# A linear-attention layer and its feed-forward layer on eight cores: the prefix in 32 steps of 512 tokens instead of 16 of 1024

**Profile.** The page is one execution under the profiler, slowest core; times in us unless marked ns, Lnnn a source line. Parts: engine busy times, 40 slices in busy tenths (PEclk is TensorE's granted clock), DMA queues, the critical chain, the costliest instruction groups (busy, mean ns, idle before and its releaser), DMA issues.

```text
span 452.1 us, 7250 instructions; the slowest of 8 cores (450.6 to 452.1 us)
## 1 busy us (share of the span) xinstructions
PE 431.5 (95%) x2284; PEld 207.9 (46%) x2284; DVE 292.7 (65%) x483; ACT 167.9 (37%) x182; POOL 211.2 (47%) x242
## 2 busy tenths in 40 slices
PE   6399999999999999997999999999999999999996
PEld 2365444544444444433445444444444444444443
DVE  0847655375556888985876756666666666764776
ACT  1686644454543733431415324032142141222240
POOL 0881101166566435683366553454553454656210
PEclk9599999999999999998999999999999999999999
DMA  7999921546564735340110211202124112111114
GB/s 203 226 213 192 223 94 49 146 150 146 208 163 164 237 97 184 129 122 25 49 57 37 94 49 47 93 14 83 46 93 141 46 49 93 41 55 54 41 48 186
DMA packets 15957, 49.58 MB, mean 110 GB/s; under 512 B 2202, under 2 KB 2202, under 8 KB 15920
## 3 DMA queue, kind: packets, MB, share of 16 engines
q1 hardware_dynamic: 9072, 31.51, 20.1%
q0 software_dynamic: 6272, 15.52, 15.6%
q10 hardware_dynamic: 576, 2.10, 1.7%
HBM read 47.32 MB, written 8.39 MB: 123 GB/s over the span
## 4 chain that ended last, share of the span: by engine, by line
PE 90%; DVE 3%; issue 2%; DMA 2%; ACT 2%; POOL 0%; DVEq 0%; SPq 0%; ACTq 0%; POOLq 0%
PE PS L359 56%; PE PS L488 13%; PE PS L508 12%; PE PS L327 3%; DMA XT<-x_pre 2%; PE PS L351 2%; PE PS L343 2%; PE PS L452 1%; ACT lnc L782 1%; PE PS L469 1%; ACT lnT L790 1%; DVE bn L585 0%; DVE bn L586 0%; DVE KP L735 0%; DVE X L684 0%
## 5 line engine op out<-in xcount | busy, mean ns | idle before, releaser
L359 PE MATMUL PS<-lnT,WV 128*128 128x512 bf16 x496 | 115.0, 379 | 0.3 <-DVE KP L735 0.3
L359 PE MATMUL PS<-lnT,WK 128*128 128x512 bf16 x496 | 115.1, 379 | 0.0
L816 ACT ACTIVATE TH<-PS 128x512 f32<-128x512 f32 x32 | 19.1, 598 | 167.1 <-PE PS L359 167.1
L359 PEld LDWEIGHTS PS<-lnT,WK 128*128 128x128 bf16 x496 | 47.7, 98 | 59.8 <-issue 3.8
L359 PEld LDWEIGHTS PS<-lnT,WV 128*128 128x128 bf16 x496 | 47.9, 98 | 55.7 <-issue 0.7
L359 PE MATMUL PS<-lnT,WR 128*128 128x512 bf16 x256 | 60.5, 379 | 0.0
L488 PE MATMUL PS<-WO,yT 128*128 128x512 bf16 x256 | 59.4, 386 | 0.1
L508 PE MATMUL PS<-WF,ln2T 128*128 128x512 bf16 x256 | 57.7, 379 | 0.0
L911 POOL TENSOR_TENSOR rs<-ve,kconst 128x1 f32<-128x1 f32 x32 | 19.7, 617 | 74.4 <-DVE ve L590 74.3
L782 ACT ACTIVATE lnc<-XT,nb,rs 128x1024 bf16<-128x1024 f32 x27 | 33.5, 1239 | 38.8 <-POOL nb L914 38.8
L934 POOL TENSOR_TENSOR SQ<-SQ,iota 128x512 f32<-128x512 f32 x28 | 45.8, 1637 | 4.0
(11 more groups left out here) (101 smaller groups left out, 483.0 us busy)
## 6 DMA issues: line engine op xcount, KB each, us to landing
XT<-x_own SPq DMA_DIRECT2D x18, 512.0 KB, 4.9
XR<-x_own SPq DMA_DIRECT2D x14, 512.0 KB, 3.3
out<-X SPq DMA_DIRECT2D x14, 512.0 KB, 2.7
XT<-x_pre SPq DMA_DIRECT2D x10, 512.0 KB, 8.9
X<-WfT POOLq DMA_DIRECT2D x8, 512.0 KB, 4.5
WK<-WkT POOLq DMA_DIRECT2D x8, 256.0 KB, 13.4
WV<-WvT POOLq DMA_DIRECT2D x8, 256.0 KB, 15.0
WR<-WrT POOLq DMA_DIRECT2D x8, 256.0 KB, 5.2
```

Source lines behind the costliest of these rows:

```text
L359: ins = e.matmul(psum, W[:, m * 1024 + kc * 128: m * 1024 + (kc + 1) * 128], lnT[:, o:o + 512], start=(kc == 0), stop=(kc == 7))
```

**Old kernel.**

- time, median of 3 runs: 454.1 us (453.86 to 454.28)
- profiled execution: its own time: 453.68 us
- its span on the slowest core: 452.1 us
- TensorE (PE) busy: 431.5 us, 95%
- VectorE (DVE) busy: 292.7 us, 65%
- GpSimd (POOL) busy: 211.2 us, 47%
- ScalarE (ACT) busy: 167.9 us, 37%
- mean granted TensorE clock, core 7: 0.985

**Computes.**

```python
# x: (4, 4096, 1024); LN is a layernorm without weights
h  = LN(x)
r, k, v = sigmoid(h @ Wr.T), h @ Wk.T, h @ Wv.T
scale = exp(t * log(sigmoid(decay)))              # t: token index
state = cumsum(k * v / clip(scale, 1e-10), axis=time) * scale
x1 = x + rmsnorm(r * state) * ln_w @ Wo.T
h2 = LN(x1)
out = x1 + h2 @ W.T + b + h2 @ (up_aux @ lora_up @ lora_down @ down_aux).T
```

**Patch.** The prefix now has 32 steps of 512 tokens: all eight `m` on chunks 0 to 3, then all eight on chunks 4 to 7, and so on. The first projections need four chunks, and each step of the first eight needs a new pair of weight tiles. Chunks 0 and 1 are loaded in two halves on two queues, ahead of the identity and the constants; the first K tile is issued before any wait; chunks 4 to 7 are loaded after K tiles 1 to 4 have landed. There are 28 dummy products (`zeros`) before the first transposes and 5 after each of the first two. VectorE evacuates chunks 2 and 3. In the own part, the statistics and norms of the last eight chunks (24 to 31) move from own steps 0, 2, .. 14 to own steps 8, 10, .. 22, with the loads behind them.

```diff
-NP, NO, NG = 16, 32, 16
+NP, NO, NG = 32, 32, 16
...
+        norm_step = {4: 1, 5: 2, 6: 4, 7: 5}
+        for c in range(8, 24):
+            norm_step[c] = 8 + (c - 8) // 2 * 3 + c % 2
...
-            return 24 + i // 2 if i < 16 and i % 2 == 1 else None
+            return 20 + i // 2 if 8 < i < 24 and i % 2 == 1 else None
...  (sync_program)
+            for c in range(2):
+                e.dma_start(out=x_tile(c)[0:64], in_=x_pre[c * 128:c * 128 + 64, :]
+                            ).then_inc(x_sem(c)[0], 16)
+            e.dma_start(out=ident[:], in_=id_h).then_inc(d_id, 16)
             e.dma_start(out=cst[:], in_=cst_h).then_inc(d_cst, 16)
-            x_load(0)
-            e.dma_start(out=ident[:], in_=id_h).then_inc(d_id, 16)
             x_load(2)
-            e.wait_ge(d_x[0], 16)
-            x_load(4)
-            e.wait_ge(d_x[2], 16)
-            x_load(6)
+            for c in range(4, 8):
+                e.wait_ge(d_wk[c - 3], 16)
+                x_load(c)
...  (tensor_program)
-            for _ in range(24):
-                e.matmul(bank(0), warm[:, 0:128], warm[:], start=True, stop=True)
+            zeros(28)
             turn(0)
+            zeros(5)
             turn(1)
+            zeros(5)
             turn(2)
...
+                proj(bank(n % 2), WK, m, q).then_inc(p_k, 1)
+                if turn_of(n) is not None:
+                    turn(turn_of(n))
                 if n < 8:
                     e.wait_ge(d_wv[m], 16)
+                e.wait_ge(v_uv, n - 1)
+                proj(bank(2 + n % 2), WV, m, q).then_inc(p_v, 1)
...  (own steps)
                     g = (b - 1) * 4 + m // 2
                     if g >= 1:
                         turn_second(g - 1)
-                    squares(g)
-                    out_proj(g)
-                    if g >= 1:
+                        squares(g)
+                        out_proj(g)
                         ffn(g - 1)
+                    else:
+                        out_proj(g)
+                        squares(g)
...  (vector_program, prefix step n)
-                e.scalar_tensor_tensor(KP[:], ET[n % 2][:], cE[:, m:m + 1],
-                                       bank(2 * (n % 2), 2), ALU.min, ALU.mult
+                e.scalar_tensor_tensor(kp_own(n), e_own(n), cE[:, m:m + 1],
+                                       bank(n % 2), ALU.min, ALU.mult
                                        ).then_inc(v_uk, 1)
-                stats(8 + n)
+                if n >= 8 and norm_of(n) is not None:
+                    stats(norm_of(n))
...
+                if n < 8 and norm_of(n) is not None:
+                    stats(norm_of(n))
...  (own steps)
-                if b <= 1 and m % 2 == 0:
-                    stats(24 + i // 2)
+                if 1 <= b <= 2 and m % 2 == 0:
+                    stats(20 + i // 2)
...  (gpsimd_program)
-            e.wait_ge(d_x[0], 16)
             weights(WK, Wk_h, 0, d_wk)
+            e.iota(iota[:], pattern=[[1, 512]], base=0, channel_multiplier=0, ...
+            e.wait_ge(d_x[0], 32)
             weights(WV, Wv_h, 0, d_wv)
             rsqrt_first(0)
             weights(WK, Wk_h, 1, d_wk)
             rsqrt_first(1)
             weights(WV, Wv_h, 1, d_wv)
             rsqrt_first(2)
-            for m in range(2, 7):
-                rsqrt_first(m + 1)
+            weights(WK, Wk_h, 2, d_wk)
+            rsqrt_first(3)
+            weights(WV, Wv_h, 2, d_wv)
+            for m in range(3, 8):
                 weights(WK, Wk_h, m, d_wk)
                 weights(WV, Wv_h, m, d_wv)
```

More of the change, by code:

```diff
@@ L69, in build_nc @@
         TH = [sb(f"TH{k}", [128, 512], F32) for k in range(2)]
-        iota = sb("iota", [128, 1024], F32)
+        iota = sb("iota", [128, 512], F32)
         bb = sb("bb", [128, D], F32)
         SQ = [sb(f"SQ{k}", [128, 512], F32) for k in range(2)]
+        sq1 = sb("sq1", [128, 512], F32)
         ones = sb("ones", [128, 1], F32)
@@ L82, in build_nc @@
         tb = sb("tb", [128, 4], F32)
-        bpre = sb("bpre", [128, 16], F32)
+        bpre = sb("bpre", [128, 32], F32)
         bown = sb("bown", [128, 32], F32)
-        acc = sb("acc", [128, 16], F32)
+        acc = sb("acc", [128, 32], F32)
         carry = sb("carry", [128, 8], F32)
@@ L130, in build_nc @@
         v_sq = sem("v_sq")
-        v_uk, v_uv = sem("v_uk"), sem("v_uv")
+        v_uk, v_uv, v_ev = sem("v_uk"), sem("v_uv"), sem("v_ev")
         v_car = sem("v_car")
@@ L178, in x_sem @@
             if c < 8:
-                return d_x[c], 16
-            return d_x[(c - 8) % 3], 16 * ((c - 8) // 3 + 2)
+                return d_x[c], 32 if c < 2 else 16
+            k = (c - 8) % 3
+            return d_x[k], 16 * ((c - 8) // 3 + (3 if k < 2 else 2))
         def lnc_of(c):
@@ L185, in turn_bank, with norm_of, turn_of, wait_turned @@
         def turn_bank(c):
-            k = (1, 5, 3, 7)[c % 4] if c < 8 else 6 + c % 2 if c < 23 else 1
+            k = 4 + c % 4 if c < 8 else 4 + c % 2 if c < 23 else 1
             return bank(k).bitcast(BF16)
-        def turns_of(n):
-            return {3: (8, 9), 4: (10,), 5: (11,), 6: (12,), 7: (13, 14), 8: (15,),
-                    }.get(n, (7 + n,) if n > 8 else ())
+        norm_step = {4: 1, 5: 2, 6: 4, 7: 5}
+        for c in range(8, 24):
+            norm_step[c] = 8 + (c - 8) // 2 * 3 + c % 2
+        def norm_of(n):
+            return next((c for c in norm_step if norm_step[c] == n), None)
+        def turn_of(n):
+            return next((c for c in norm_step if norm_step[c] + 2 == n and c < 23), None)
+        def wait_turned(e, c):
+            if c in (2, 3):
+                e.wait_ge(v_ev, c - 1)
+            else:
+                e.wait_ge(a_ev, c + 1 if c < 2 else c - 1)
         def own_chunk(i):
@@ L248, in x_next @@
             def x_next(c):
-                e.wait_ge(a_ap, c - 3 if c < 11 else c - 2)
+                e.wait_ge(a_ap, 8 if c < 11 else c - 2)
                 x_load(c)
@@ L270, in store @@
                             ).then_inc(st_sem(g), 16)
+            for c in range(2):
+                e.dma_start(out=x_tile(c)[0:64], in_=x_pre[c * 128:c * 128 + 64, :]
+                            ).then_inc(x_sem(c)[0], 16)
+            e.dma_start(out=ident[:], in_=id_h).then_inc(d_id, 16)
             e.dma_start(out=cst[:], in_=cst_h).then_inc(d_cst, 16)
-            x_load(0)
-            e.dma_start(out=ident[:], in_=id_h).then_inc(d_id, 16)
             x_load(2)
-            e.wait_ge(d_x[0], 16)
-            x_load(4)
-            e.wait_ge(d_x[2], 16)
-            x_load(6)
-            for c in range(8, 28):
+            for c in range(4, 8):
+                e.wait_ge(d_wk[c - 3], 16)
+                x_load(c)
+            for c in range(8, 27):
                 x_next(c)
             residual(0)
-            x_next(28)
             residual(1)
-            for c in range(29, 32):
-                x_next(c)
+            x_next(27)
             for g in range(12):
                 residual(g + 2)
+                if g < 4:
+                    x_next(28 + g)
                 if g >= 1:
@@ L309, in block_ready @@
             def block_ready(q):
-                e.wait_ge(a_ev, 4 * q + 4)
+                wait_turned(e, 4 * q + 3)
             def turn(c):
@@ L315, in turn @@
                     e.wait_ge(d_id, 16)
[L316 to L320, removed]
+                if 4 <= c < 10:
+                    wait_turned(e, c - 4)
+                elif 10 <= c < 23:
+                    wait_turned(e, c - 2)
                 elif c == 23:
-                    e.wait_ge(v_uk, 16)
-                else:
-                    e.wait_ge(a_ev, c)
+                    e.wait_ge(v_uk, NP)
+                elif c >= 24:
+                    wait_turned(e, c - 1)
                 for k in range(8):
@@ L338, in turn_second @@
                 else:
-                    e.wait_ge(a_ev, 32)
+                    wait_turned(e, 31)
                     e.wait_ge(a_ev2, g)
@@ L362, in proj, with zeros @@
                 return ins
[L364 to L368, removed]
+            def zeros(count):
+                for _ in range(count):
+                    e.matmul(bank(7), warm[:, 0:128], warm[:], start=True, stop=True)
             e.wait_ge(v_kc, 3)
-            for _ in range(24):
-                e.matmul(bank(0), warm[:, 0:128], warm[:], start=True, stop=True)
+            zeros(28)
             turn(0)
+            zeros(5)
             turn(1)
+            zeros(5)
             turn(2)
-            e.wait_ge(a_ev, 2)
+            wait_turned(e, 1)
             e.wait_ge(d_wk[0], 16)
@@ L395, in tensor_program @@
[L395 to L403, removed]
+            proj_half(bank(3), WV, 1, 0, 0)
+            wait_turned(e, 3)
+            proj_half(bank(0), WK, 0, 0, 1).then_inc(p_k, 1)
@@ L404, in tensor_program @@
+            proj_half(bank(2), WV, 0, 0, 1).then_inc(p_v, 1)
+            proj_half(bank(1), WK, 1, 0, 1).then_inc(p_k, 1)
```

(141 more changed lines are left out.)

32 lines of the change are left out of this document (5 added, 27 removed).

**Outcome.** New time over old: 1.0032, so close to no change.

The change makes the kernel slower by 0.3%: 455.93 us against 454.28 us, medians of ten runs each (ratio 1.0032, 95% interval 1.002 to 1.0045). The profiled execution is the quickest of the ten, 454.40 us, so its spans show the loss at its smallest.

The account below looks back on a forecast made before the run. TensorE was taken to bound the kernel nearly everywhere, 95% busy. 5 us from the start plus 2 us from the later wait made 7 us, from 454.1 to 447.1 us, range 443.0 to 451.5.

Parts of the forecast that it names:

- the start: Start through eighth step: weights from 2 us, last landing near 45, eighth step ending 48 to 50 us; 5 us earlier.
- The rest of the prefix: Prefix after the eighth step: same TensorE work; smaller VectorE and ScalarE steps cost a few us that stay hidden.
- the rival named in the prediction: First eight steps: late weights stop TensorE, clock halves, end at 56 us, 2.2 us not won, 456 us; slower 0.08.
- the later wait: Own block 0: TensorE's 2.2 us wait before the squares, which should go as four statistics leave VectorE.
- The own part: Own block 0: four statistics fewer on VectorE remove the 2.2 us wait before the squares; counted as 2 us.

**Why the prediction was wrong: the order inside the start and GpSimd's other work.**

It forecast 447.1 us, 7 us faster; the kernel takes 455.9 us, 1.65 us slower. The step that failed is the start, priced at minus 5 us: the eighth step was to end at 48 to 50 us instead of 53.8 and ended at 54.7 us in the mean, 0.7 us later than the kernel before had done as many products. The rest of the prefix was called the same work with its costs hidden, and was not; it lost another 1.8 us in the mean of the cores.

**The main cause.** The first K tile, let go at 1.6 us, makes chunk 2 late, and the scaling of the WO tiles on GpSimd makes later norms late; together they turn the prefix part of the change into a loss of 4.4 us, if its two parts simply add up, while the part in the own steps gains 2.8. The split comes from the own part alone on the kernel before: 451.5 us, against 455.9 for the whole change and 454.3 before. Each fault was removed alone with one edit of the changed kernel: with the first K tile again behind chunk 0 it took about 452.4 us (ratio to before 0.9947, three executions), with the scaling of WO behind each pair of norms 452.7 us (0.9964). With the WO edit and the first K and V tiles behind chunk 1 it took 450.7 us. So without these two faults the new prefix is worth about 1 us more than the old one (0.9 by the medians, 1.4 by the ratios 0.9914 and 0.9945, whose intervals touch), not 5.

**The start.** The prediction took weight loads that start at 2 instead of 11 us as pure gain: the last tile would land near 45 us, and the eighth step end near 50. It had added up the work of the DMA engines and not asked in which order it is needed. The last V tile landed at 47 to 52 us, 1.7 to 5 us before its product started, and on seven of eight cores TensorE waited for no weight tile at all: the weights did not set the pace. What did was the first product. Eight steps are 27.7 us of products by the prediction's own figure, so an end near 49 us needs a first product near 20 us or earlier, and it came at 21.3 to 22.6 us. The ungated K tile shares the engines with the first four chunks. Between 6 and 9 us, on core 2, its queue held 47.8% of them and the chunks' queues moved 0.47 MB; with that tile issued behind chunk 0 they moved 0.73 MB. Chunk 2's statistics started at 15.8 to 17.1 us; with the tile behind chunk 0 at 12.2 to 13.3 us, and in the kernel before at 13.2 to 14.8. The Trainium skill, "DMA: Bandwidth & Descriptors", section "Issuing engines are not separate DMA queues", says that DMAs started by ScalarE, SyncE or GpSimd run on the same 16 engines and interleave. The trace agrees, with these shares.

The late chunk did more than hold its own work. GpSimd issues K tile 2 behind the norm of chunk 2, at 19.0 to 20.2 us, where before it was issued at 18.2 to 19.9. The DMA engines were busy for 0.68 and 0.77 of the time from 15 to 20 and from 20 to 25 us on core 5, and the head start in weights was gone before it counted. TensorE stood 2 to 5 us for chunk 2 and then ran its first products at half clock (the 1.2 GHz level), 1.87 us for eight of 256 columns that take 1.04 at full clock. That is no new cost: the kernel before ran its first products so too, 1.91 us for eight. The first product started at 21.3 to 22.6 us, 1.6 us later in the mean than before (19.4 to 21.6).

With the K tile behind chunk 0, or both first tiles behind chunk 1, the first product came at 17.0 to 18.8 us and the eighth step ended at 51.3 us in the mean. So even a start without the fault is worth 2.7 us there (54.0 before), about half of the 5 forecast. The other parts of the new start (the halved loads, the dummy products, the copies moved to VectorE) were not varied alone.

Two things that look like the cause are not shown to be it. TensorE's own order (chunk 2 turned ahead of the first products), changed alone, gives nothing: with those products first the kernel took 456.2 us, since ScalarE's order has the norm of chunk 2 ahead of the copy they need. The copy did stand behind that norm, which itself waited 4.56 us for chunk 2. The Trainium skill, "PSUM — Partial Sum Buffer", section "Engine vs sequencer instructions", calls the queues of ScalarE, VectorE and GpSimd strict FIFO. The trace agrees. Whether the late chunk would do no harm with both engines' orders changed is open. And the rival named in the prediction, TensorE stopping ahead of each of the first eight steps for weights so that they end at 56 us and the kernel takes 456, came near both numbers by luck: in the profile only one core of eight waits for weight tiles, 2.3 us, and the 2.2 us of the later wait, which that rival left unwon, were won.

**The prefix after the start.** The prediction called it the same TensorE work with a few us on VectorE and ScalarE that stay hidden, and passed over GpSimd, which was 47% busy. Norms came evenly before, one chunk per step of 6.9 us. Now they come in pairs, two chunks 3.5 us apart and then a gap, and GpSimd's program still has 2.85 us of scaling a WO tile, and a wait of up to 3.0 us for that tile, between the two. With the wait that is more than 3.5 us, so the second chunk is late and TensorE waits 0.2 to 2.0 us a core between 100 and 154 us. With the scaling behind the pair these waits are 0 and the kernel takes 452.7 us, 3.2 less. That is more than any core's wait in the one profile. The mean of the cores falls by 1.9 us, and the slowest core comes nearer to the mean, from 2.8 to 1.5 us above it (medians over the executions): the waits differ from core to core and run to run, and the slowest core counts.

**The own part** was forecast at minus 2 us and is worth 2.8 (1.6 to 3.4 by the interval). TensorE's wait for the WF tile (the feed-forward weights) went as said. What the prediction did not have is the clock: on six of eight cores that wait was followed by 3.4 us at half clock, and sixteen output products took 5.2 us instead of 3.6. A norm's wait of 1.1 us stands in its place, and no core shows half clock after it.

**The range** was too narrow for a start in which the engines' orders and the DMA engines' load both change: 443 to 451.5 us left out every outcome in which the start gives nothing.

**What to carry to other kernels.**

Before a load is let go early, ask which data the first result needs last, and what shares the DMA engines with it: one tile of weights too early moved that data by 3 to 4 us and the whole kernel by over 3. When work is regrouped (one item per long step becomes two in three short steps), check the shortest distance between two items on every engine in the path, also on the engine that is half idle, against the longest thing its program has between them. And where the metric is the slowest of eight cores, a new wait that differs by core costs its worst case.

**What was not expected of the hardware.**

- One 256 KB weight tile, about 1.8 us of all 16 engines by the totals before the change, moved the statistics of chunk 2 by 3 to 4 us (15.8 to 17.1 us against 12.2 to 13.3). The total moved from 4 to 17 us is the same with and without the gate, 2.71 MB on core 3 of the changed kernel and 2.74 MB on core 2 of the one with that tile behind chunk 0; the order differs. Why it is twice the tile's own time stays open.
- A wait of 2.2 us in mid-kernel was followed by 3.4 us at half clock on six of eight cores, and on none of eight after a wait of 1.1 us at the same place. The length of the wait does not decide alone: with the first K and V tiles behind chunk 1, one core kept the full clock after a wait of 2.96 us for chunk 4, while three cores fell to half after 2.2 to 2.5 us.
- The start without its fault runs into the next late chunk. With both faults removed, seven of eight cores wait 2.3 to 3.5 us for chunk 4 and have 3.4 us at half clock after it. The two edits gain 5.3 us together against 6.9 as a sum, a difference that is not clear of noise; what chunk 4 costs stays open, since an earlier load of it was not tried.
